# A softmax normalisation in two halves on GpSimd, and a key spread read from PSUM on VectorE

## The edit

GpSimd normalises heads 8 to 11 of each attention in two instructions of two heads each, the second behind a semaphore of the first; TensorE's transposes wait for the second. VectorE spreads the upper keys of the second attention from the PSUM bank of the projection, and not from the copy of it in SBUF; the copy is still made, for other readers. Two semaphores go: the one between that copy and the spread, and the one between `res` and a later `gather`, each between two steps of one engine.

```diff
             def gather(t):
-                if t > 1:
-                    pool.wait_ge(res_ready, t - 1)
                 pool.indirect_dma_start(xg[:, t % 2, :], ...)
...
-                pool.tensor_tensor(hrow(t), xg[:, t % 2, :], pebo_sb[:], ALU.add).then_inc(res_ready, 1)
+                pool.tensor_tensor(hrow(t), xg[:, t % 2, :], pebo_sb[:], ALU.add)
...
-            def norm2(t):
+            def norm2a(t):
                 pool.wait_ge(r2_ready, t + 1)
-                pool.tensor_tensor(prob[:, 8:12, :], prob[:, 8:12, :], rsum[:, 8:12, None].broadcast_to([P, 4, P]),
-                                   ALU.mult).then_inc(pn2_ready, 1)
+                pool.tensor_tensor(prob[:, 8:10, :], prob[:, 8:10, :], rsum[:, 8:10, None].broadcast_to([P, 2, P]),
+                                   ALU.mult).then_inc(pn2a_ready, 1)
+
+            def norm2b(t):
+                pool.wait_ge(pn2a_ready, t + 1)
+                pool.tensor_tensor(prob[:, 10:12, :], prob[:, 10:12, :], rsum[:, 10:12, None].broadcast_to([P, 2, P]),
+                                   ALU.mult).then_inc(pn2b_ready, 1)
...
-            def norq2(t):
+            def norq2a(t):
                 pool.wait_ge(rq2_ready, t + 1)
...
+            def norq2b(t):
+                pool.wait_ge(qn2a_ready, t + 1)
...
             def pT2(t):
-                pe_.wait_ge(pn2_ready, t + 1)
+                pe_.wait_ge(pn2b_ready, t + 1)
...
             def p2T2(t):
                 pe_.wait_ge(q1_ready, t + 1)
-                pe_.wait_ge(qn2_ready, t + 1)
+                pe_.wait_ge(qn2b_ready, t + 1)
...
             def qk2eva(t):
                 dve.wait_ge(qk2_ps, t + 1)
-                dve.tensor_copy(qk2a[:].rearrange("p n k -> p (n k)"), QA2).then_inc(qk2a_ready, 1)
+                dve.tensor_copy(qk2a[:].rearrange("p n k -> p (n k)"), QA2)
...
             def spr21(t):
-                dve.wait_ge(qk2a_ready, t + 1)
-                dve.tensor_tensor(kb2_hi[:], qk2a[DT:P, 1:2, :].broadcast_to([DT, RH, P]),
+                dve.tensor_tensor(kb2_hi[:], QA2[DT:P, None, P:2 * P].broadcast_to([DT, RH, P]),
                                   maskb_sb[DT:P, 1, :, None].broadcast_to([DT, RH, P]), ALU.mult).then_inc(kb2_hi_ready, 1)
```

More of the change, by code:

```diff
@@ L245, in tower_kernel @@
         x_ready = sem("x_ready")
-        res_ready = sem("res_ready")
         xT_ps = sem("xT_ps")
@@ L259, in tower_kernel @@
         r2_ready = sem("r2_ready")
-        pn2_ready = sem("pn2_ready")
+        pn2a_ready = sem("pn2a_ready")
+        pn2b_ready = sem("pn2b_ready")
         pT0_ps = sem("pT0_ps")
@@ L283, in tower_kernel @@
         qk2_ps = sem("qk2_ps")
-        qk2a_ready = sem("qk2a_ready")
         qk2b_ready = sem("qk2b_ready")
@@ L298, in tower_kernel @@
         rq2_ready = sem("rq2_ready")
-        qn2_ready = sem("qn2_ready")
+        qn2a_ready = sem("qn2a_ready")
+        qn2b_ready = sem("qn2b_ready")
         p2T0_ps = sem("p2T0_ps")
@@ L520, in spr20 @@
                                    maskb_sb[:, 0, :, None].broadcast_to([P, RH, P]), ALU.mult).then_inc(kb2_lo_ready, 1)
-            def norq2(t):
+            def norq2a(t):
                 pool.wait_ge(rq2_ready, t + 1)
-                pool.tensor_tensor(prob2[:, 8:12, :], prob2[:, 8:12, :], rsum2[:, 8:12, None].broadcast_to([P, 4, P]),
-                                   ALU.mult).then_inc(qn2_ready, 1)
+                pool.tensor_tensor(prob2[:, 8:10, :], prob2[:, 8:10, :], rsum2[:, 8:10, None].broadcast_to([P, 2, P]),
+                                   ALU.mult).then_inc(qn2a_ready, 1)
+            def norq2b(t):
+                pool.wait_ge(qn2a_ready, t + 1)
+                pool.tensor_tensor(prob2[:, 10:12, :], prob2[:, 10:12, :], rsum2[:, 10:12, None].broadcast_to([P, 2, P]),
+                                   ALU.mult).then_inc(qn2b_ready, 1)
             def eps3(t):
@@ L583, in body @@
                 at(i, 7, ids)
-                at(i, 1, norm2)
+                at(i, 1, norm2a)
+                at(i, 1, norm2b)
                 at(i, 2, h1b)
                 at(i, 7, sc1)
-                at(i, 4, norq2)
+                at(i, 4, norq2a)
+                at(i, 4, norq2b)
             pool.wait_ge(zeros_ready, 3)
```

## What the kernel has to compute

```python
# first attention, 12 heads of 16
weights = softmax(einsum('bhqd,bhkd->bhqk', q, k) / sqrt(16))
h1 = layer_norm(x + attn(weights, v) @ wo + bo)
h  = layer_norm(h1 + relu(h1 @ w1 + b1) @ w2 + b2)
# second attention, keys and queries of the same projection sizes
xn = (h - mean) / sqrt(var + 1e-5)
attn = softmax(einsum('bhqz,bhkz->bhqk', Q, K) * betas)
h  = h + T1(attn, K) + T2(attn, Q)
# then the top 2 of 8 experts, added to h
```

## Where the time went without the edit

| what | value |
|---|---|
| median of 3 runs | 1705.52 us (1703.37 to 1706.81) |
| profiled execution, its own time | 1704.15 us |
| its span in the trace | 1702.3 us |
| TensorE matmul busy (PE) | 1605.3 us, 94% |
| VectorE busy (DVE) | 1360.4 us, 80% |
| ScalarE busy (ACT) | 1115.6 us, 66% |
| GpSimd busy (POOL) | 951.7 us, 56% |
| busy in the stretch 600 to 800 us | PE 192.99, DVE 181.19, ACT 164.47, POOL 111.17 us |
| granted TensorE clock in that stretch | 1.00 |
| one iteration in the chain of waits (starts of the second feed-forward matmuls at 701.13 and 719.82 us) | 18.69 us |

### Its profile

How to read it: one execution, slowest core, us unless ns; L and a number is a source line. 1 busy time by engine, 2 the same in 40 slices (tenths; PEclk the granted TensorE clock), 3 DMA queues, 4 the chain that set the end, 5 groups by cost and what they waited for, 6 DMA issues and landing times.

```text
span 1702.3 us, 51507 instructions
## 1 busy us (share of the span) xinstructions
PE 1605.3 (94%) x17594; PEld 1444.9 (85%) x17594; DVE 1360.4 (80%) x4649; ACT 1115.6 (66%) x4627; POOL 951.7 (56%) x1313
## 2 busy tenths in 40 slices
PE   4899999999999999999999999999869999999997
PEld 3788888888888888888888888888759999999997
DVE  3689899999989998998899999989765666666664
ACT  3688888888888888887888888888623222222221
POOL 3345555555555555555555555555533666666666
PEclk8999999999999999999999999999979999999999
DMA  8000100000010001000100000000013444444443
GB/s 274 8 11 24 28 21 21 26 26 21 20 27 24 21 23 28 21 21 23 28 21 21 26 26 21 21 26 23 21 50 70 69 68 66 66 65 67 66 66 38
DMA packets 63816, 67.89 MB, mean 40 GB/s; under 512 B 9858, under 2 KB 59523, under 8 KB 63363
## 3 DMA queue, kind: packets, MB, share of 16 engines
q0 software_dynamic: 28800, 32.85, 11.9%
q1 hardware_dynamic: 34242, 32.05, 6.5%
q10 hardware_dynamic: 576, 0.41, 0.1%
HBM read 30.02 MB, written 35.27 MB: 38 GB/s over the span
## 4 chain that ended last, share of the span: by engine, by line
PE 66%; DVE 25%; DMA 4%; issue 2%; ACT 2%; POOL 1%; POOLq 0%; DVEq 0%
PE ps L901 9%; PE ps L728 7%; PE ps L881 6%; PE ps L711 5%; DVE prob L1154 5%; PE ps L654 4%; PE ps L667 4%; PE ps L690 4%; PE ps L888 4%; PE ps L797 3%; DVE kb_hi L1247 3%; PE ps L719 3%; DMA out<-prob,dest 3%; DVE h L1195 2%; DVE imp L1325 2%; PE ps L622 2%
## 5 line engine op out<-in xcount | busy, mean ns | idle before, releaser
L942 ACT ACTIVATE prob<-ps,nmax 128x128 f32<-128x128 f32 x1536 | 548.4, 397 | 42.2 <-DVE nmax L1143 42.2
L942 ACT ACTIVATION_READ_ACCUMULATOR prob<-ps,nmax 128x1 f32 x1536 | 362.6, 236 | 0.0
L604 POOL DMA_INDIRECT out<-prob,dest x136 | 227.8, 1675 | 46.1 <-issue 26.2
L667 PE MATMUL ps<-id_sb,prob 128*128 128x128 f32 x1536 | 229.1, 280 | 20.1 <-DVE prob L1154 13.4
L1143 DVE TENSOR_REDUCE nmax<-ps 128x8 f32<-128x1024 f32 (+1 forms) x256 | 240.9, 942 | 8.6 <-PE ps L654 8.6
L1070 ACT ACTIVATE prob<-ps 128x512 f32<-128x512 f32 x102 | 60.8, 596 | 276.4 <-PE ps L888 276.4
L667 PEld LDWEIGHTS ps<-id_sb,prob 128*128 128x128 f32 x1536 | 184.1, 146 | 37.0 <-ACT prob L942 17.9
L1154 DVE TENSOR_TENSOR prob<-prob,rsum 128x1024 f32<-128x1024 f32 x128 | 157.3, 1229 | 0.3
L933 ACT ACTIVATE probT<-ps 128x512 f32<-128x512 f32 x192 | 117.3, 612 | 57.5 <-PE ps L667 57.5
L728 PE MATMUL ps<-w_sb,hid 128*128 128x192 f32 x768 | 135.7, 327 | 0.5 <-ACT hid L982 0.5
L602 POOL TENSOR_TENSOR ptick_sb<-half_sb 128x1 f32<-128x1 f32 x136 | 67.5, 496 | 120.2 <-DVE prob L1503 93.8
(11 more groups left out here) (238 smaller groups left out, 4870.2 us busy)
## 6 DMA issues: line engine op xcount, KB each, us to landing
xr<-regions SPq DMA_DIRECT2D x136, 100.5 KB, 2.6
m_sb<-in_m SPq DMA_DIRECT2D x2, 3072.0 KB, 15.8
out<-h_ring SPq DMA_DIRECT2D x64, 96.0 KB, 1.6
out<-prob,dest POOLq DMA_INDIRECT x136, 3.9
regions<-xs,slot POOLq DMA_INDIRECT x128, 2.7
w_sb<-in_w SPq DMA_DIRECT2D x2, 576.0 KB
xg<-in_emb,idx_sb POOLq DMA_INDIRECT x64, 3.5
regions<-zero_rows SPq DMA_DIRECT2D x1, 804.0 KB, 5.6
```

The costliest lines, as they stand in the source:

```text
L604: pool.indirect_dma_start(out, bass.IndirectOffsetOnAxis(ap=dest[n][:, 0:1], axis=0), yo[:, n % 4, :], None, compute_op=ALU.add).then_inc( ...
L667: mm = pe_.transpose(dst[:, n * P:(n + 1) * P], src[:, 4 * part + n, :], id_sb[:])
L942: e = act.activation(dst[:, h, :], bank[:, n * P:(n + 1) * P], ACT.Exp, bias=nm[:, h:h + 1], accum_out=ls[:, h:h + 1])
```

## Measured

Faster: a run takes 1.7% less time than it did.

| | before | after |
|---|---|---|
| median | 1704.47 us (1703.37 to 1706.81, 4 runs) | 1675.18 us (1674.78 to 1675.59, 4 runs) |
| ratio to before, 95% interval | | 0.9829 (0.9818 to 0.9841) |
| span of the profiled execution | 1702.3 us | 1673.5 us |
| TensorE matmul busy in 600 to 800 us | 192.99 us | 198.28 us |

The account below looks back on a forecast made before the run. TensorE was taken to set the pace, busy 192.99 of 200 us. Of its 0.55 us stand per tile, 0.1 us was expected back: 0.45 us x 64 = 29 us gained, giving 1677 us, range 1664 to 1696.

Parts of the forecast that it names:

- The stand as the limit of the gain: TensorE, before the transposes of h1, stands 0.55 us per tile for VectorE; any saving beyond that is lost.
- The spread, said to save 0.39 us on the way: VectorE's second-attention key spread, 0.88 us beside GpSimd's, read from PSUM like the first attention's 0.489 us: saves about 0.39 us.
- The halves, said to save 0.4 to 0.5 us on the way: GpSimd's normalisation in halves lets VectorE's h1 in after some 0.5 us instead of 1.08: saves 0.4 to 0.5 us.
- the 0.85 us of the forecast: PSUM spread and halved normalisation together, on VectorE's way to h1: about 0.85 us saved per tile.
- The reason for the halves' gain: On VectorE's way, h1 waits for GpSimd's four-head normalisation, 1.08 us; with halves it gets in after some 0.5 us.
- The price of the second attention's halves: Before the transposes behind that normalisation: halves up to 0.61 us each, 0.2 us more and a VectorE step between; taken as 0.1 us per tile.
- The way to slower: VectorE takes the gap, second half 0.6 us late, TensorE waits 0.3 us more per tile, old stand remains: about 1725 us; slower 0.05.

Follow-up runs that it names:

- the spread alone: The kernel before with only the second attention's upper-key spread read from PSUM, GpSimd's normalisations whole: 1690.13 us, ratio 0.991.

## Afterwards

### Why the prediction came out

Here the way is VectorE's, from the addition behind the second feed-forward matmuls to the end of h1.

**The main cause.** Before the change TensorE's matmuls stood 0.55 us in every tile for VectorE's h1 (20.3 us over 37 tiles), because GpSimd held VectorE up on that way. The change takes that stand away: the kernel went from 1704.47 to 1675.18 us, 0.46 us per tile, and the chain of waits, which was 66% TensorE and 25% VectorE, is now 91% TensorE and 3% VectorE. The cause is shown by a run in which the normalisations stay whole and the first attention's was only moved behind the step of GpSimd that waits for h1, with the spread from PSUM: with no halves at all it took 1673.52 us.

**The stand as the limit of the gain** was right. The forecast took 0.55 us per tile as the most there is to gain. With the second attention's normalisation left whole and the rest changed, the time was 35.75 us below that of before, 0.56 us per tile: the whole stand. Moving the whole normalisation behind h1 shortens the way further, to 5.91 us from 6.29, and gave no more: from the first of these additions to the last it took 1136.5 us, with the first attention's halves in its place 1135.1 us.

**The spread, said to save 0.39 us on the way**, was mis-sized, and read from the wrong engine. The instruction saved more, 880 to 426 ns, but that doesn't reach h1: in every tile h1, or the step just ahead of it, stood until GpSimd's normalisation ended. What reaches h1 is GpSimd's own gain. Its residual addition, the step behind its own spread, is no longer kept back by VectorE's and took 593 and not 776 ns; its normalisation ended 0.36 us earlier, counted from the start of its own spread. VectorE met the residual addition all the same, one step later: a product ahead of its cast fell from 450 to 168 ns, the cast rose from 131 to 483. With the spread alone the way fell from 7.00 us (mean of 6.95 and 7.05) to 6.71, 0.29 us, and the time by 15.74 us, 0.25 us per tile. That is less than the 0.36 us because the small sum now stands there in every tile, and behind it h1 ends 0.36 us after the normalisation; where h1 stood there itself, it ended 0.22 us after.

**The halves, said to save 0.4 to 0.5 us on the way**, held: alone they shortened it by 0.42 us (to 6.58, mean of 6.53 and 6.62). Together that is 0.71 us, which is what the changed kernel shows (7.00 to 6.29), and not the 0.85 us of the forecast; since both are above 0.55 us, the time hardly felt the error. The forecast's limit covered it; its sum was not right.

**The reason for the halves' gain was incomplete.** The forecast let h1 in at the end of the first half and said nothing of what the semaphore between the halves does. With two halves but no semaphore between them the kernel took 1690.37 us, no better than with whole normalisations and the same spread (1690.13 us). The forecast had read a tile in which h1 itself waits; in 20 of 37 tiles before, and in every tile of the changed kernel, it is the small sum of the importances ahead of h1. The sum takes the one place at the end of the first half, and h1 needs the pause that the semaphore makes.

**The price of the second attention's halves**, put at 0.1 us per tile, was right in kind and nearly in size: with that normalisation whole the kernel took 1668.67 us beside 1674.09 us, 0.085 us per tile. The size was a choice between nothing and 0.2 us that no row gave, so that it came so near, and with it the forecast of 29 us to the measured 29.29, is in part luck. **The way to slower**, with the old stand still there and a late second half, did not occur: the wait of the matmuls for h1 is gone, and the lateness is 0.09 us (0.53 in place of 0.44 us in the chain).

The Trainium skill, "SBUF — State Buffer", section "Who interferes with whom", says that a VectorE instruction with two inputs in SBUF contends with a GpSimd instruction that reads SBUF, that whichever is issued first has the shared port for the whole instruction while the other is blocked, and that VectorE with at most one SBUF input outside its two-port modes runs free. The traces agree on the spread: with keys and mask in SBUF it took 880 ns beside GpSimd's, with the keys in PSUM 426 ns, and in the one tile where it was first, from SBUF, 0.42 us. The cast, with one input in SBUF, was held up too, 483 ns; no run shows whether it ran in such a mode. And a held VectorE instruction ended sooner behind GpSimd's than its own length: the spread 0.28 us behind (0.42 alone), the sum 0.02 (0.21 alone).

### What to carry to other kernels

When a VectorE step on the critical chain shows two lengths in the trace, look for the GpSimd instruction that ends just before it does; take one of the step's operands from PSUM, or move or split the GpSimd work where the step meets it. Here a split was of use only with a pause between its parts, as two VectorE steps stood there, and only where VectorE waits: the same split of the second attention's normalisation made a tile 0.085 us longer. Price such a change by when GpSimd's work ends, and not by the length of the VectorE step alone. How much can be gained is read from the wait of the engine that sets the pace, not from the shortened instructions.

### What the runs showed of the hardware

At the boundary of two GpSimd instructions that follow each other without a wait, exactly one waiting VectorE instruction came in, in each of 38 tiles: a sum over 8 numbers ended 0.02 us after the first half, and the next one, h1, took 0.84 us, held until the second half ended. With a semaphore between the halves, a pause of 0.08 us in the trace, two came in, h1 took 0.41 us, and GpSimd's second half was the one held up, 0.75 in place of 0.61 us. Also a very small VectorE instruction is held up: the cast of two numbers per partition took 483 ns beside GpSimd's residual addition, 131 ns otherwise. Which of two is held up went by which started first: VectorE's spread took 0.88 us when it started 0.01 us behind GpSimd's, and 0.42 us when it started 0.05 us ahead, where GpSimd's took 0.85 us and not 0.61.
